# A two-layer graph network on one core: packed block numbers, eight gather buffers, f32 transposes for the source rows

### Which function is being tuned?

```python
edge_input = concatenate([h[row], h[col], edge_attr])        # 412,500 x 272
m_ij = silu(silu(edge_input @ eW1 + eb1) @ eW2 + eb2)        # 412,500 x 128
agg  = segment_sum(m_ij, row)
x    = x + h + silu(concatenate([h, agg]) @ nW1 + nb1) @ nW2 + nb2
# second layer: hop 0 sums the weighted rows of x @ W0 once, hop 1 those of x @ W1 twice
def _spmm(row, col, val, v): return segment_sum(val[:, None] * v[col], row)
y = where(deg > 0, agg / deg, 0) + b
out = x + concatenate([adaptive_enc(y0), adaptive_enc(y1)])
```

### What does the change do?

Four block numbers of 7 bits are packed into one word, once for the tiles (`d_four`) and once for the windows (`s_four`). The edge stage and `spread` on TensorE, and `gathered` on VectorE, load words and take them apart by shift and mask in registers; `spread` now does so for two chunks at a time, before for eight. `gathered` has eight gather buffers in place of four, eight PSUM banks for its sums in place of four, steps of 16 windows in place of 8, and adds a sum four windows after it was made in place of two; its weighted rows move to the rest of `d_all`. In the message stage the gathered rows are turned by transposes that come first in the accumulation, in place of f32 products with the identity that came last. The semaphores of the message and node stages are freed before the first spread.

```diff
+        d_four = d_all[0:1, 0:CHUNKS]
+        s_four = d_all[0:1, CHUNKS:CHUNKS + GF // CH]
+        def packed(v, link, into, row):
+            by_four = row.rearrange("l (c t) -> l c t", t=CH)
+            link(v.tensor_single_scalar(into, by_four[:, :, CH - 1], 7, op=ALU.logical_shift_left))
+            for t in range(CH - 2, -1, -1):
+                link(v.tensor_tensor(into, into, by_four[:, :, t], ALU.bitwise_or))
+                if t:
+                    link(v.tensor_single_scalar(into, into, 7, op=ALU.logical_shift_left))
+
+        def by_fours(eng, row, first, n, most):
+            return [((word >> (7 * t)) & 127).with_bounds(min_val=0, max_val=most) for word in numbers(eng, row, first, n, (1 << 28) - 1) for t in range(CH)]
...
 # edge stage, TensorE
-                    blocks = numbers(pe, d_row, i * (RING * CH), RING * CH, NBR - 1)
+                    blocks = by_fours(pe, d_four, i * RING, RING, NBR - 1)
...
 # message stage, pre1
+                    for t in range(R):
+                        pe.matmul(ps[:, PRE1 + r % 2, t * P:(t + 1) * P], gat[:, r, t, 0:D], ident[:, :], is_transpose=True,
+                                  start=(t == 0), stop=False, skip_group_check=True)
                     for s in range(3):
-                        pe.matmul(ps[:, PRE1 + r % 2, :], pt[:, r, s, :], turned_sb[:, r % 2, :], start=(s == 0), stop=False, skip_group_check=True)
-                    for t in range(R):
-                        last = pe.matmul(ps[:, PRE1 + r % 2, t * P:(t + 1) * P], gat[:, r, t, 0:D], ident[:, :], start=False, stop=True, skip_group_check=True)
+                        last = pe.matmul(ps[:, PRE1 + r % 2, :], pt[:, r, s, :], turned_sb[:, r % 2, :], start=False, stop=(s == 2), skip_group_check=True)
...
 # spread, TensorE
-                            if blocks is None:
-                                blocks = numbers(pe, d_row, (b * P + i * LONG) * CH, LONG * CH, NBR - 1)
-                            products(k, r, blocks[r * CH:(r + 1) * CH])
+                            if r % 2 == 0:
+                                blocks = by_fours(pe, d_four, b * P + at, 2, NBR - 1)
+                            products(k, r, blocks[r % 2 * CH:(r % 2 + 1) * CH])
...
 # gathered
-                LONG, BACK = 2 * RING, 2
+                LONG, AHEAD, BACK = 4 * RING, 2 * RING, RING
...
-                            wait(pool, s_wgt, (k - RING + 1) * ON_ACT)
+                            wait(pool, s_wgt, (k - AHEAD + 1) * ON_ACT)
...
-                            if r == 0:
-                                blocks = [None] * skip + numbers(v, s_row, i * LONG - BACK + skip, LONG - skip, NBR)
+                            if r == 0:
+                                skip = 1 if first else 0
+                                blocks = [None] * (skip * CH) + by_fours(v, s_four, i * (LONG // CH) - 1 + skip, LONG // CH - skip, NBR)
...
-                            wait(pe, s_add, k - RING + 1)
+                            wait(pe, s_add, k - 7)
```

More of the change, by code:

```diff
@@ L71, in gnn @@
     WINDOWS = (n_edges + (R - 1) * NBR * NBR) // R
-    GF = up((WINDOWS + NBR * (P - 1)) // P, 8)
+    GF = up((WINDOWS + NBR * (P - 1)) // P, 16)
     GP = GF // 8
@@ L82, in gnn @@
     NQ = NB // 4
-    assert GP <= P and NB <= P and CHUNKS % RING == 0 and GF % RING == 0 and C % LOAD == 0 and P * C > n_edges
+    assert GP <= P and NB < P and CHUNKS % RING == 0 and GF % RING == 0 and C % LOAD == 0 and P * C > n_edges
     assert (NBR + 5 + P // KS) * KS * RADIX + 6144 < (1 << 20) - 2048 and C <= TILES
@@ L125, in gnn @@
         eps = sb("eps", [P, 1])
-        d_all = sb("d_all", [P, TILES], i32)
-        d_row = d_all[0:1, :]
+        WORDS_D = max(TILES, CHUNKS + GF // CH + RING * R * (2 * FO + 1))
+        d_all = sb("d_all", [P, WORDS_D], i32)
+        d_four = d_all[0:1, 0:CHUNKS]
+        s_four = d_all[0:1, CHUNKS:CHUNKS + GF // CH]
+        assert CHUNKS + GF // CH + RING * R * (2 * FO + 1) <= WORDS_D
         starts = sb("starts", [P, 2, NBR])
@@ L525, in _ @@
                      v.tensor_copy(ident_b[:, :], ident[:, :]))
-                link(v.tensor_copy(d_row, low[0:1, :]))
+                link(v.tensor_copy(d_all[0:1, 0:TILES], low[0:1, :]))
+                words = b[0:1, 0:CHUNKS].bitcast(i32)
+                packed(v, link, words, d_all[0:1, 0:TILES])
+                link(v.tensor_copy(d_four, words))
             @block.scalar
@@ L975, in _ @@
                 link(v.tensor_copy(s_row, s_f[:, :]))
+                packed(v, link, s_four, s_row)
                 v.wait_ge(s_fd, 16)
@@ L1523, in chunk @@
                     def chunk(b, n, i):
-                        blocks = None
                         for r in range(LONG):
@@ L1547, in gathered @@
             with ExitStack() as st:
-                LONG, BACK = 2 * RING, 2
-                wix = sb(name + "_wix", [P, 2, RING], i32, stack=st)
-                gat = from_tail(0, RING * R * width).rearrange("p (k t w) -> p k t w", k=RING, t=R)
-                wgt = from_tail(RING * R * width, RING * R * width).rearrange("p (k t w) -> p k t w", k=RING, t=R)
+                LONG, AHEAD, BACK = 4 * RING, 2 * RING, RING
+                wix = sb(name + "_wix", [P, 2, AHEAD], i32, stack=st)
+                gat = from_tail(0, AHEAD * R * width).rearrange("p (k t w) -> p k t w", k=AHEAD, t=R)
+                wgt = d_all[:, CHUNKS + GF // CH:CHUNKS + GF // CH + RING * R * width].bitcast(f32).rearrange("p (k t w) -> p k t w", k=RING, t=R)
                 hot = sb(name + "_hot", [P, RING, R, P], stack=st)
@@ L1556, in gathered @@
                                                                            sem(name + "_zeroed"), sem(name + "_turn"))
-                s_gat = [sem(f"{name}_gathered{r}") for r in range(RING)]
+                s_gat = [sem(f"{name}_gathered{r}") for r in range(AHEAD)]
                 ON_ACT = R - 1
@@ L1565, in gather @@
                             k = i * LONG + r
-                            if r % RING == 0:
-                                pool.wait_ge(s_wix, i * (LONG // RING) + r // RING + 1)
+                            if r % AHEAD == 0:
+                                pool.wait_ge(s_wix, i * (LONG // AHEAD) + r // AHEAD + 1)
                                 pool.sem_inc(s_turn, 1)
-                            wait(pool, s_wgt, (k - RING + 1) * ON_ACT)
+                            wait(pool, s_wgt, (k - AHEAD + 1) * ON_ACT)
                             pool.sem_inc(s_turn, 1)
-                            wait(pool, s_wgv, k - RING + 1)
+                            wait(pool, s_wgv, k - AHEAD + 1)
                             pool.sem_inc(s_turn, 1)
-                            pool.indirect_dma_start(gat[:, r % RING, :, :].rearrange("p t w -> p (t w)"), None, table,
-                                                    bass.IndirectOffsetOnAxis(ap=wix[:, r // RING, r % RING:r % RING + 1], axis=0)).then_inc(s_gat[r % RING], 16)
+                            pool.indirect_dma_start(gat[:, r % AHEAD, :, :].rearrange("p t w -> p (t w)"), None, table,
+                                                    bass.IndirectOffsetOnAxis(ap=wix[:, r // AHEAD, r % AHEAD:r % AHEAD + 1], axis=0)).then_inc(s_gat[r % AHEAD], 16)
                     looped(pool, GF // LONG, gather)
@@ L1579, in window @@
                     def window(q, half):
-                        v.tensor_copy(wix[:, half, :], windows[:, bass.ds(q * RING, RING)]).then_inc(s_wix, 1)
+                        v.tensor_copy(wix[:, half, :], windows[:, bass.ds(q * AHEAD, AHEAD)]).then_inc(s_wix, 1)
                     for half in range(2):
@@ L1590, in one_hot @@
                                         iota_n[:, :].unsqueeze(1).to_broadcast([P, R, P]), ALU.is_equal).then_inc(s_hot, 1)
-                        v.wait_ge(s_gat[r % RING], i * (LONG // RING * 16) + (r // RING + 1) * 16)
-                        v.tensor_scalar(wgt[:, r % RING, R - 1, :], gat[:, r % RING, R - 1, :], f_w[:, bass.ds(k, 1), R - 1], None, ALU.mult).then_inc(s_wgv, 1)
+                        v.wait_ge(s_gat[r % AHEAD], i * (LONG // AHEAD * 16) + (r // AHEAD + 1) * 16)
+                        v.tensor_scalar(wgt[:, r % RING, R - 1, :], gat[:, r % AHEAD, R - 1, :], f_w[:, bass.ds(k, 1), R - 1], None, ALU.mult).then_inc(s_wgv, 1)
                     def add(k, r, block_):
@@ L1596, in add @@
                         if by_rows:
-                            row, sums = into[:, bass.ds(block_, 1), :].rearrange("p a f -> p (a f)"), ps[:, r % RING, 0:width]
+                            row, sums = into[:, bass.ds(block_, 1), :].rearrange("p a f -> p (a f)"), ps[:, r % 8, 0:width]
                         else:
-                            row, sums = into[:, bass.ds(block_, 1), :].rearrange("p a f -> p (a f)"), ps[0:width, r % RING, 0:P]
+                            row, sums = into[:, bass.ds(block_, 1), :].rearrange("p a f -> p (a f)"), ps[0:width, r % 8, 0:P]
                         wait(v, s_add, k)
```

(21 more changed lines are left out.)

### What does the profiler show before the change?

How to read it: one execution, slowest core, us unless ns; L and a number is a source line. 1 busy time by engine, 2 the same in 40 slices (tenths; PEclk the granted TensorE clock), 3 DMA queues, 4 the chain that set the end, 5 groups by cost and what they waited for, 6 DMA issues and landing times. The chain is left out here.

```text
span 15787.8 us, 348657 instructions
## 1 busy us (share of the span) xinstructions
PE 10849.8 (69%) x87319; PEld 9597.2 (61%) x87320; DVE 9023.1 (57%) x28943; ACT 5981.5 (38%) x12819; POOL 6594.1 (42%) x6544
## 2 busy tenths in 40 slices
PE   3413555555555539999999996777777778877664
PEld 1212444444444439999999995666666667765553
DVE  7997555555555534444444444444677744446667
ACT  1201333333333314444444444333566622225553
POOL 0214777777777752222222220000466600017774
PEclk9655555566665569999999997888899988889997
DMA  4331333333333323333333333878666654443334
GB/s 137 112 106 33 59 60 60 60 59 60 59 60 59 60 41 97 97 97 97 97 97 97 97 93 97 154 150 155 158 171 171 170 90 79 78 78 87 86 87 84
DMA packets 1900247, 1494.15 MB, mean 95 GB/s; under 512 B 593919, under 2 KB 1704191, under 8 KB 1900023
## 3 DMA queue, kind: packets, MB, share of 16 engines
q1 hardware_dynamic: 1530231, 769.82, 21.0%
q0 software_dynamic: 313472, 685.18, 20.3%
q10 hardware_dynamic: 56448, 37.89, 0.8%
HBM read 868.86 MB, written 623.37 MB: 95 GB/s over the span
## 5 line engine op out<-in xcount | busy, mean ns | idle before, releaser
L717 POOL DMA_INDIRECT rec<-edge_dr,ixr x3328 | 3276.9, 985 | 1314.0 <-issue 868.4
L1629 ACT ACTIVATE big_a<-big_a,f_w 128x129 f32<-128x129 f32 (+1 forms) x5760 | 1743.6, 366 | 1284.2 <-DMA big_a<-hop_dr,j_wix 713.8
L1097 POOL DMA_INDIRECT big_a<-row_dr,wix x960 | 908.9, 947 | 2736.7 <-PE ps_e L1215 2654.7
L795 ACT ACTIVATE turned<-ps 128x1024 bf16<-128x1024 bf16 x832 | 851.3, 1023 | 3057.0 <-PE ps L822 3046.6
L820 PE MATMUL ps<-ident_b,hot_d 128*128 128x128 bf16 x3328 | 471.1, 291 | 2123.3 <-DVE dup L766 2123.3
L1573 POOL DMA_INDIRECT big_a<-hop_dr,j_wix x960 | 1095.8, 1141 | 1836.2 <-DVE j_wix L1580 1427.5
L1573 POOL DMA_INDIRECT big_a<-hop_dr,g_wix x960 | 999.1, 1041 | 1965.5 <-DVE g_wix L1580 1464.3
L820 PEld LDWEIGHTS ps<-ident_b,hot_d 128*128 128x128 bf16 x3328 | 266.4, 124 | 2329.0 <-DVE dup L766 2267.6
L837 PE MATMUL ps<-big_a,turned 128*128 x9984 | 1437.7, 301 | 0.1
L1645 PE MATMUL g_ps<-big_a,g_hot 128*128 128x129 f32 x7680 | 1105.0, 296 | 409.1 <-ACT big_a L1629 256.3
L1647 PE MATMUL j_ps<-j_hot,big_a 128*65 128x128 f32 x7680 | 1040.5, 289 | 476.6 <-ACT big_a L1629 318.7
(11 more groups left out here) (332 smaller groups left out, 24890.6 us busy)
## 6 DMA issues: line engine op xcount, KB each, us to landing
row_dr<-rows SPq DMA_DIRECT2D x832, 260.0 KB
hop_dr<-big_a SPq DMA_DIRECT2D x832, 258.0 KB, 4.9
hop_dr<-big_a SPq DMA_DIRECT2D x832, 130.0 KB, 4.7
big_a<-p_dr SPq DMA_DIRECT2D x960, 96.0 KB, 1.9
ring<-in_edges SPq DMA_DIRECT2D x202, 320.0 KB, 3.5
rec<-edge_dr,ixr POOLq DMA_INDIRECT x3328
edge_dr<-ring SPq DMA_DIRECT2D x101, 320.0 KB, 3.8
big_a<-row_dr,wix POOLq DMA_INDIRECT x960, 3.4
```

Of the source, the lines that this page charges most:

```text
L717: pool.indirect_dma_start(rec[:, r, t, :], None, edge_dr, bass.IndirectOffsetOnAxis(ap=ixr[:, r, t:t + 1], axis=0)).then_inc(s_rec[r], 16)
L795: act.activation(turned_sb[:, r % 2, :, :], turned_ps[r % 2], ACT.Copy).then_inc(s_cp, 1)
L1097: pool.indirect_dma_start(gat[:, r, :, :].rearrange("p t w -> p (t w)"), None, row_dr, bass.IndirectOffsetOnAxis(ap=wix[:, r:r + 1], axis= ...
L1629: act.activation(wgt[:, r % RING, t, :], gat[:, r % RING, t, :], ACT.Copy, scale=f_w[:, bass.ds(k, 1), t]).then_inc(s_wgt, 1)
```

### How long did it take before?

| what | us |
|---|---|
| time, median of 3 runs | 15,806.98 (15,800.55 to 15,826.2) |
| profiled execution: its own time | 15,789.39 |
| profiled execution: its span | 15,787.8 |
| edge stage (first to last copy of L795) | 1,360 to 5,655 |
| message stage (L1040 to L1249) | 5,833 to 9,457 |
| spread "f" | 9,748 to 11,191 |
| gathered "g" | 11,198 to 12,702 |
| spread "i" | 12,706 to 14,120 |
| gathered "j" | 14,126 to 15,638 |

### Faster or slower?

The kernel now needs 1.6% less time.

The changed kernel takes 15,541.1 us (median of 4 runs, 15,532.6 to 15,546.6) where the kernel before took 15,805.4 us beside it: a ratio of 0.9835 (95% interval 0.9823 to 0.9848). It is faster by 264 us; 14,450 us was forecast. The profiled execution has a span of 15,531.0 us, 257 us less than before.

A forecast was written before the change was run, and what follows sets the result against it. TensorE bounds the message stage, its register loads stall the spreads, GpSimd paces the gathering stages: 15,807 - 480 - 300 - 220 - 220 - 150 + 15 = about 14,450 us, expected between 14,150 and 14,850 us.

The forecast's parts named there:

- The spreads, the step that failed: Both spreads: packed words remove TensorE's long load pause at a steady 1.18 us a chunk; 220 and 300 us less.
- The load's own term: Spreads, TensorE's sequencer: a pair of chunks loads two registers in about 0.15 us.
- The limit of the first spread: First spread: DMA engines 80% busy, 1,154 us of work, so it stops near 1,220 us.
- The message stage: Message stage, bound by TensorE: four transposes replace eight product instructions, 0.5 us saved in each of 960 windows, 480 us.
- The gathering stages: Gathering stages: eight buffers leave GpSimd's 1.25 to 1.4 us a window; 220 us less for the first, 150 the second.
- The slower end: Spreads: arithmetic at 0.9 us a pair in the open, slow clock kept; 1,830 us each, kernel near 16,600; slower 0.03.

### Why was the prediction wrong?

The sign was right and the size was not: 15,541 us where 14,450 was forecast. Point by point, with the change in each stage:

- **The spreads, the step that failed.** The forecast let the pause go that the kernel before had once in eight chunks (2.2 to 2.7 us of register loads), kept the steady pace of 1.18 us a chunk, priced the load of two words for a pair of chunks at 0.15 us, and charged 50 ns for each number that is taken apart, 0.4 us a pair, partly hidden behind products. It gave 220 us less for the first spread and 300 for the second. Measured: 184 us more (1,440 to 1,624) and 271 more (1,411 to 1,682). That is 975 us of the 1,091 by which the forecast missed.
- **The main cause** is the register arithmetic on TensorE's sequencer. With the same small loads and the same addresses, but plain numbers that need no arithmetic, the spreads took 1,308 and 1,290 us and the kernel 14,834 in place of 15,541: the shifts and masks cost 708 us in the two spreads, 0.43 us a chunk or 0.85 a pair, where the forecast had at most 0.4 a pair.
- **How it costs so much.** The seven shifts and masks of a chunk last 36 ns each by their records, 0.25 us together. But in the trace of the changed kernel the sequencer's next record starts 97 ns after each, so the seven take 0.68 us of the sequencer's time, and a pair's fourteen 1.36 us. They stand between the products: within a chunk the sequencer needs 0.32 to 0.33 us for a tile of two products with them and 0.12 to 0.13 without, and TensorE itself needs 0.22. With them the sequencer sets the pace, and eight weight loads take 1.28 us in place of 0.97. The weight load of 6,608 of 6,656 tiles starts at most 105 ns after the address that it needs; with plain numbers the median is 0.27 to 0.29 us, so there the sequencer is ahead. The bursts account for 478 of the 708 us.
- **The rest is the pause.** A sequencer that is ahead starts a load while products are still under way: with plain numbers 658 of 830 loads started before the last weight load of their pair, with arithmetic 87. The pauses before pairs shrank by 250 us in all without it, though the loads were no shorter. One load of eight packed words for eight chunks, arithmetic kept, gave 221 and 279 us back. Without arithmetic, and with one address for a chunk in place of four, two words a pair and eight words for eight chunks came to the same 1,202 and 1,199 us in the first spread. The Trainium skill, "Advanced Engine Details and Errata", section "Sequencer Loop", says that engine instructions are pushed into a queue while control instructions are executed by the sequencer itself. Read that way, arithmetic costs nothing as long as the queue holds work; the trace agrees, and shows that here it hardly ever did.
- **The load's own term was wrong too.** Two words took 0.60 and 0.78 us in the median, and never under 0.53, where 0.15 was forecast. Without arithmetic the spreads were still 88 and 190 us above the forecast of 1,220 and 1,100 us; this load and the stores (below) are what is left to explain that, and no run parts them.
- **Small loads themselves were a good idea.** With plain numbers, eight registers for each pair in place of 32 for eight chunks took the kernel from 15,160 to 14,834 us, and the two spreads from 2,902 to 2,598. The long load left TensorE idle for 3 us, and what came next ran at the lower clock level (2.07 us for eight products in place of 1.05; the granted clock of the spreads was 0.86 and 0.87 with it, 1.00 with small loads).
- **The limit of the first spread.** The forecast read its DMA share of 80% as 1,154 us of work that can't shrink. The same bytes showed 734 us of DMA time in the changed kernel (0.45 of 1,632 us) and 1,196 with small loads of plain numbers (0.91 of 1,314). A share of busy DMA engines is not an amount of work. The two kernels without arithmetic and with one address a chunk both stopped near 1,200 and 1,170 us, and there ScalarE waited for its stores 405 of 900 us. A store landed after 4.8 us with four row buffers; the second spread, with half the bytes, landed its stores after 4.9 us and stopped at nearly the same time. So a limit near the forecast 1,220 us exists, but it looks like one of landing time and buffers; that is argued, as no run had more buffers.
- **The message stage**: forecast 480 us less, measured 337. The mechanism was right, and TensorE's own pace fell by 0.47 us a window (0.43 us for four transposes, 0.89 for the eight products), which is 451 us. The term was too large by a wait that was hidden before: once in four windows TensorE stands for VectorE's mask. That window takes 0.38 us more, 240 times 0.38, 91 us. VectorE's sequencer loads four registers in 0.96 us just as often, which is the likely reason. Some 20 us are left that nothing here places.
- **The gathering stages**: forecast 220 and 150 us less, measured 217 and 149. What was left was indeed GpSimd's pace, 1.00 and 1.08 us a gather on average and 0.30 between two. The eight buffers, the longer steps and the packed numbers of the windows were not run apart. On VectorE too a number takes a shift and a mask (3,360 records, 1.75 a window), and no loss of it shows.
- **The slower end** that was thought possible, 1,830 us a spread, took arithmetic at 0.9 us a pair in the open and the lower clock for every pair. The first came true, 0.85 us; the second did not, the granted clock was 1.00.

### What carries over to other kernels?

That no engine shows register arithmetic as busy does not make it free. On an engine that is fed with short instructions, count the sequencer's records (ALU_OP, FUSED_REGOPS, TENSOR_LOAD) for each instruction before adding any; price them by the distance from one start to the next, not by how long a record lasts; and compare the sum with what the engine needs for the instruction. Look at the pace of a burst, not only at pauses. Before packing numbers to load fewer registers, try loading fewer at a time: small, frequent loads of plain numbers beat both the long load and the packed words here. When one stage is made quicker, look at what each engine does once in several rounds, since that is what shows next.

### What did the runs show of the hardware that was not expected?

- A shift or mask of a register lasts 36 ns by its record on TensorE's sequencer, but the next record starts 97 ns after it (median over both spreads of the changed kernel). Two of them for each tile took the sequencer from 0.12 to 0.32 us a tile in the first spread, past the 0.22 us of the engine.
- A register load's price depends on the engine: 32 registers took 2.24 us at least on TensorE and 16 took 1.10 (70 ns each), four took 0.30 us on SyncE, but four took 0.96 us and eight 1.85 on VectorE (230 to 240 ns each).
- In the spreads a load of two words never took less than 0.53 us, while four words took 0.33 us in the edge stage of the same kernel. The Trainium skill, "DMA: Bandwidth & Descriptors", section "Latency and other measured facts", has a floor of about 600 ns for this instruction; the edge stage is below it, and what makes the difference is open.
- A full granted clock can go with a slower stage: the spreads went from 0.87 and 0.88 to 1.00 and became 13% and 19% longer.
- A transpose of 128x128 f32 on TensorE is one instruction and takes half the time of the product with the identity, 0.11 us against 0.22 at the full clock, and can open an accumulation that bf16 products then continue.
